# The order of score products and probability transposes inside an attention unit

## The edit

The one loop over the three parts becomes two. Before, TensorE issues scores 0, transposes 0, scores 1, transposes 1, scores 2, transposes 2; after, scores 0, 1, 2 and then transposes 0, 1, 2. No other engine's program is changed, and neither is any wait. The steps 16 and 17 of the last group have no scores, so nothing changes in them.

```diff
                         for n in range(3):
                             if u < UNITS or not last:
                                 scores(g, u, n)
+                        for n in range(3):
                             turn_probs(g, u - 2, n)
                         for work, i in fills(u, last):
```

## What the kernel has to compute

```python
x = x + 0.5 * ffn(layernorm(x))
x = x + attn(layernorm(x))
x = x + 0.5 * ffn(layernorm(x))

# inside attn, for each of 2 sequences and 32 heads (q, k: 128 + 64 wide, v: 128 wide)
scores = jnp.einsum('bhqd,bhkd->bhqk', qf, kf) * scale
scores = jnp.where(causal, scores, jnp.finfo(scores.dtype).min)
probs = jax.nn.softmax(scores, axis=-1)
o = jnp.einsum('bhqk,bhkd->bhqd', probs, v)
return o.transpose(0, 2, 1, 3).reshape(b, s, H * VD) @ Wo
```

## The kernel as it stood

| what | value |
|---|---|
| time, median of 3 | 1005.18 us (1004.74 to 1006.19) |
| span of the profiled execution | 1002.8 us |
| TensorE busy | 956.9 us, 95% |
| VectorE busy | 528.6 us, 53% |
| ScalarE busy | 465.0 us, 46% |
| GpSimd busy | 261.0 us, 26% |
| transposes (L794), busy | 105.2 us, x640 |
| copies of transposed parts (L1040), mean | 517 ns, x192 |

### Its profile

One profiled execution on the slowest core, in us unless ns is written; L12 is line 12 of the kernel. 1 busy time (PEld: TensorE's weight loads), 2 busy tenths in 40 slices (PEclk: granted clock), 3 DMA queues, 4 the chain that ended last, 5 costly groups with the idle time before them and its releaser, 6 DMA issues.

```text
span 1002.8 us, 15105 instructions
## 1 busy us (share of the span) xinstructions
PE 956.9 (95%) x5201; PEld 753.7 (75%) x5201; DVE 528.6 (53%) x1210; ACT 465.0 (46%) x1194; POOL 261.0 (26%) x364
## 2 busy tenths in 40 slices
PE   5899999999899999899999899999999999999997
PEld 4778888887667777677777677777776688888886
DVE  5742243226867777267774377773777452223222
ACT  4600010004779888079883388871988310011000
POOL 4030003002444444044452154450444040000000
PEclk9989999999989999989999799999999999999999
DMA  8994000004201100021000211001000392001001
GB/s 258 328 421 151 1 1 0 1 1 126 64 22 43 43 22 2 34 74 43 22 2 1 65 43 43 22 2 49 16 1 1 146 429 118 1 1 43 1 1 42
DMA packets 30299, 67.17 MB, mean 67 GB/s; under 512 B 6816, under 2 KB 17184, under 8 KB 27408
## 3 DMA queue, kind: packets, MB, share of 16 engines
q1 hardware_dynamic: 26784, 65.81, 18.0%
q10 hardware_dynamic: 3440, 0.36, 0.3%
HBM read 46.76 MB, written 19.40 MB: 66 GB/s over the span
## 4 chain that ended last, share of the span: by engine, by line
PE 90%; ACT 3%; DVE 3%; issue 2%; DMA 1%; ACTq 0%; POOL 0%; SPq 0%; DVEq 0%
PE bank L603 24%; PE bank L774 12%; PE bank L615 12%; PE bank L827 9%; PE bank L794 7%; PE bank L809 7%; PE bank L756 3%; PE bank L752 2%; PE bank L778 2%; PE bank L754 1%; PE bank L755 1%; PE bank L753 1%; PE bank L737 1%; PE bank L727 1%; PE bank L669 1%
## 5 line engine op out<-in xcount | busy, mean ns | idle before, releaser
L603 PE MATMUL bank<-XT,W 128*128 128x512 f32 (+1 forms) x1056 | 248.9, 392 | 2.6 <-DVE XT L1128 2.6
L603 PEld LDWEIGHTS bank<-XT,W 128*128 128x128 f32 (+1 forms) x1056 | 197.4, 187 | 47.5 <-DVE XT L1128 2.9
L933 ACT ACTIVATE S<-bank 128x512 f32<-128x512 f32 (+1 forms) x44 | 26.3, 598 | 311.0 <-PE bank L603 311.0
L1193 DVE TENSOR_TENSOR H<-bank,S 128x512 f32<-128x512 f32 (+1 forms) x44 | 30.4, 691 | 250.8 <-PE bank L603 250.8
L774 PE MATMUL bank<-KT,QH 128*128 128x512 f32 (+3 forms) x512 | 140.5, 356 | 8.7 <-issue 5.9
L1032 ACT ACTIVATE PR<-bank,small 128x512 f32<-128x512 f32 (+3 forms) x256 | 131.7, 531 | 1.1 <-DVE small L1332 0.9
L1040 ACT COPY PT<-bank 128x512 f32<-128x512 f32 (+1 forms) x192 | 98.6, 517 | 62.6 <-PE bank L794 58.0
L500 POOL TENSOR_TENSOR QF<-QF,SB 64x512 f32<-64x512 f32 x64 | 81.1, 1267 | 177.7 <-DVE SB L1325 175.2
L1332 DVE TENSOR_REDUCE small<-bank 128x1 f32<-128x512 f32 (+3 forms) x256 | 110.7, 482 | 23.8 <-PE bank L778 22.2
L504 POOL TENSOR_TENSOR QL<-QF,QH 128x512 fp32r<-128x512 f32 x64 | 85.8, 1360 | 120.6 <-ACT QH L1025 120.6
L794 PE MATMUL bank<-ident,PR 128*128 128x128 f32 x640 | 105.2, 280 | 6.2 <-DVE PR L1343 3.2
(11 more groups left out here) (129 smaller groups left out, 1261.0 us busy)
## 6 DMA issues: line engine op xcount, KB each, us to landing
w_scratch<-W SPq DMA_DIRECT2D x11, 1536.0 KB, 18.4
W<-w_scratch SPq DMA_DIRECT2D x11, 1536.0 KB, 23.4
rawo<-in_Wo SPq DMA_DIRECT2D x16, 512.0 KB, 3.4
rawq<-in_Wq_b SPq DMA_DIRECT2D x16, 192.0 KB, 2.4
rawq<-in_Wq_b SPq DMA_DIRECT2D x32, 96.0 KB, 2.6
raw_gu<-in_gate_w SPq DMA_DIRECT2D x10, 256.0 KB, 4.7
raw_gu<-in_up_w SPq DMA_DIRECT2D x10, 256.0 KB, 5.0
raw_d<-in_down_w SPq DMA_DIRECT2D x10, 256.0 KB, 6.1
```

Of the source, the lines that this page charges most:

```text
L603: mm = pe.matmul(b[0:p, :], W[:, slot(j), 2 * i + w, k * P:k * P + p], XT[:, x, k, :], start=(k == 0 and w == 0 and x == 0), stop=(k == KD ...
```

## Forecast, written ahead of the run

TensorE was taken to set the pace in the attention stage. 62 changed steps x 0.6 us of bank wait = 37 us, less 2 us for fewer alternations: 1005.2 + 37 - 2 gives 1040 us, range 1027 to 1050.

## Measured

The edit cost 2.8% of the run time.

The changed kernel takes 1033.27 us (median of 4 runs, 1031.39 to 1034.01); the kernel before takes 1005.68 us (median of 4, 1004.74 to 1006.76). The ratio is 1.0285, 95% interval 1.0256 to 1.0313: slower by 27.6 us. The forecast was 1040 us with a range of 1027 to 1050. The profiled execution of the changed kernel has a span of 1031.9 us, against 1002.8 us before.

What follows compares the result with a forecast made beforehand.

Steps and rivals of the forecast that it cites:

- TensorE sets the pace in the attention stage: Attention stage, 450 to 500 us: TensorE busy all 50 us, ScalarE has 6 left; stopping TensorE is paid in full.
- the third group waits for the copy of the first: Transposes sharing a bank: third group can start about 1.3 us after the first, losing about 0.6 us a unit.
- TensorE would be ready for the third group after 2 x 0.36 = 0.7 us: Transposes of a unit: four take 0.36 us of TensorE, so two groups 0.7 us, against 1.3 us for the copy.
- the alternations between scores and transposes cost nothing that the rows show: TensorE's score and transpose order: six alternations a unit become two, rows show no gap there, 2 us taken off.
- copies and exponentials come about 1 us later and that this adds little: ScalarE's copies and exponentials: about 1 us later, but value or query products precede the next scores, so little added.
- the rival with a faster kernel: Score products gain 0.1 us a unit (6 us), new wait only replaces another; about 1000 us; chance of faster 0.04.

## Review

### Why the prediction was right, and where a step missed

The main cause of the measured outcome: with all transposes of a unit together, the third group of transposes has to wait until ScalarE has copied the first group out of the PSUM bank that both use. The wait costs about 0.45 us in each of the 62 changed steps, on the engine that sets the pace; that would be 28 us, and the kernel became 27.6 us slower (1005.7 to 1033.3 us). That the two agree so closely is partly chance, because slower transposes add to it and some older waits shrink, as told below. With the third group in a free bank in 40 of those steps, in the same order, the kernel took 1016.8 instead of 1033.3 us; the same bank in the old order changed nothing (ratio 1.0003).

- That TensorE sets the pace in the attention stage, so that a stop of TensorE is paid in full: right for most steps. In the stretch from 450 to 500 us TensorE was busy for 50.00 us before and 48.33 us after, with the same granted clock (1.00). Steps that took 6.37 us (with query products) take 6.89. It does not hold at the entries and ends of the four groups of heads, as told below.
- That the third group waits for the copy of the first: right. 1.29 us lie between the starts of the first and the third group in the changed kernel, for 1.3 predicted from the copy's start (0.64 us) and length (0.58 us). The Trainium skill, page "PSUM — Partial Sum Buffer", section "PSUM bank collisions raise a hardware error", states that two different engines that access the same partitions of one bank at the same time collide, at different columns too. No run here shows a collision, since in every kernel the transposes wait for the copy.
- That TensorE would be ready for the third group after 2 x 0.36 = 0.7 us: this is the step that missed. The 0.36 us was read from a group of four between score products. Eight transposes in a row need 0.85 us (their weight loads in the changed kernel run from 474.40 to 475.25), so the wait is 1.29 - 0.85 = 0.44 us, not 0.6. With the third group in a free bank the ten transposes take 1.03 us and the step becomes 0.45 us shorter, which is the same. The kernel before already had the longer pace, in a step of its last group that has no scores (weight loads, start us, us, idle time before):

```profile
788.00 0.86 PEld L794 LDWEIGHTS bank<-ident,PR 128*128 128x128 f32 x8 [0.39 <-issue]
789.33 0.20 PEld L794 LDWEIGHTS bank<-ident,PR 128*128 128x128 f32 x2 [0.47 <-ACT PT L1040]
```

- That the alternations between scores and transposes cost nothing that the rows show, with 2 us off for fewer of them: the sign was wrong, the size small. The score products do gain, from 0.87 + 1.06 + 0.49 = 2.42 us in three pieces to 2.31 us in one. The transposes lose more, from 0.35 + 0.36 + 0.15 = 0.86 us in three pieces to 1.03 us in one. Together that is +0.06 us a step, 3.7 us. So the rival with a faster kernel, at about 1000 us, had its first half right (the scores gain 0.1 us a unit) and not its second: the new wait does not replace another one in most steps.
- That copies and exponentials come about 1 us later and that this adds little: right that it adds little. The first copy comes 1.0 to 1.5 us later, the other two and the exponentials only 0.5 us: the first exponential begins 4.35 us after the start of a step instead of 3.83. TensorE's wait for exponentials ahead of score products rises only from 2.8 to 3.7 us in its matmuls. In the steps with the free bank the first exponential began at 4.19 us, and such a step lasted 6.43 us, 0.06 more than before (6.37).

The sum with measured terms: 62 x (0.45 + 0.06) = 31.6 us, against 27.6 us between the medians and 29.1 us between the spans of the two profiled executions. In 51 of the 62 steps the traces bear the sum out: the way from the start of a step to the start of the next grows by 0.50 to 0.56 us, 26.3 us in all. The other eleven, most of them at the entries and ends of the four groups of heads, change by -0.62 to +0.82 us and come to 0.8 us together instead of 5.6. In several of them the old order waited for something else. TensorE's wait for VectorE, which normalizes the probabilities, shrinks because 1.4 us more of score products now lie before it. These are TensorE's waits ahead of the transposes (L794) and ahead of the score products (L774) by the view of waits (us in total, times, longest), first before, then after:

```profile
PE bank L774 <- issue: 5.9, 2, 3.1
PE bank L794 <- DVE PR L1343: 3.2, 4, 1.7
PE bank L774 <- ACT PR L1032: 2.8, 6, 1.2
PE bank L794 <- issue: 2.4, 2, 1.4
```

```profile
PE bank L794 <- ACT PT L1041: 15.9, 62, 1.3
PE bank L774 <- issue: 9.0, 4, 2.9
PE bank L774 <- ACT PR L1033: 3.7, 5, 1.7
PE bank L794 <- DVE PR L1344: 0.6, 1, 0.6
```

So 2.6 us of wait for VectorE are gone. The 2.4 us of "issue" (the profile names no cause) ahead of the transposes are not: ahead of the score products "issue" grew by 3.1 us. In the old order, for example, the first transposes of the step at 296.98 waited 0.88 us for VectorE, and the whole step took 7.46 us; the same step takes 6.98 us in the new order, although it pays for the bank. How the rest of the few microseconds at the entries and ends of the groups divides was read from one trace of each kernel and stays open.

In all, the direction, the place and the mechanism of the forecast were right, and its 1040 us was 6.7 us too high. The wait that was sized at 0.6 us and measured 0.45 is worth 9 us too much, because the pace of transposes was taken from a group that stood between other products. The alternations were taken 6 us too low and the shrinking of older waits, about 5 us, was left out; these two nearly cancel, which is luck.

### What to carry to other kernels

Work of another kind between two uses of a PSUM bank is what hides the copy between them. Before such work is moved away, compare the distance of the two uses, in TensorE's own pace, with landing plus copy (here 1.29 us, against 0.85 us that were left). If an order has to be changed, move the second use to a bank that is free at that moment, or leave the first use early. Here the free bank in 40 of 62 steps won back 16.4 of the 27.6 us, and with the first group left early the kernel was only 0.25% slower than before. And a pace read from a short group between other instructions is not the pace of a long run of the same instruction; look for a stretch that has the long run.

### What the runs showed of the hardware

- Transposes of 128x128 float32 blocks, each with weights of its own, go at a slower pace in a long run than in a short group. Ten in a row take 1.03 us and eight weight loads 0.85 us, 0.103 to 0.106 us each, while a group of four between other products takes 0.35 us, 0.088 us each. That the weight loads set the pace of the run, and that some of the loading hides under the neighbours of a short group, is how these rows are read here and was not tried on its own. The Trainium skill, page "TensorE: Matmul & The Clock Gate", section "LDWEIGHTS (loading the stationary operand)", gives columns / 1.2 in nanoseconds for one load, an estimate of 107 ns for 128 columns. This case's trace agrees for a run of loads (106 ns from one to the next).
- Gaps of 0.45 us in each unit of 6 to 8 us did not cost TensorE its clock: the mean granted clock is 0.979 before and 0.981 after, and 1.00 (2.4 GHz) in the stretch from 450 to 500 us in both.
- The idle time of PE in front of the third group reads 0.24 us, that of its weight loads 0.48 us, and the wait taken away was worth 0.45 us. Here the weight loads are the better measure of the wait.
